# One operation of twenty chunks, not two of ten, for spreading rows by type in the relational layers

**Profiler page.** How to read it: one execution, slowest core, us unless ns; L and a number is a source line. 1 busy time by engine, 2 the same in 40 slices (tenths; PEclk the granted TensorE clock), 3 DMA queues, 4 the chain that set the end, 5 groups by cost and what they waited for, 6 DMA issues and landing times.

```text
span 6227.9 us, 79202 instructions
## 1 busy us (share of the span) xinstructions
PE 4099.9 (66%) x24589; PEld 2748.5 (44%) x24589; DVE 4948.9 (79%) x7870; ACT 2436.9 (39%) x3724; POOL 2107.3 (34%) x1922
## 2 busy tenths in 40 slices
PE   2633333336776888888888855549998999766665
PEld 1422222223334333333333322228887888755555
DVE  8577777774433999999999988988884777499998
ACT  1167777782111233323333221226664666411111
POOL 3677777720001555555555545620000000000000
PEclk6555555557885888888888877779997999755555
DMA  1111111120000111111111111126552222133332
GB/s 40 29 47 29 27 28 27 30 71 2 1 1 12 45 47 47 43 47 47 47 46 44 46 28 27 27 79 176 177 179 76 90 90 92 57 127 129 134 128 95
DMA packets 202993, 391.54 MB, mean 63 GB/s; under 512 B 72643, under 2 KB 117334, under 8 KB 202095
## 3 DMA queue, kind: packets, MB, share of 16 engines
q1 hardware_dynamic: 140895, 364.98, 18.2%
q0 software_dynamic: 61712, 21.50, 2.9%
HBM read 267.74 MB, written 125.06 MB: 63 GB/s over the span
## 4 chain that ended last, share of the span: by engine, by line
PE 39%; DVE 27%; issue 18%; POOL 12%; ACT 3%; DMA 1%; DVEq 0%; SPq 0%; ACTq 0%; POOLq 0%
POOL sorted_d L658 12%; PE ps L1057 10%; PE ps L1027 8%; DVE arena L1725 5%; PE ps L857 5%; PE ps L917 4%; PE ps L1094 3%; PE ps L1003 3%; DVE arena L1747 2%; DVE arena L1736 2%; DVE arena L1597 2%; DVE arena L1754 2%; PE ps L790 1%; DVE arena L1763 1%; DVE arena L1737 1%
## 5 line engine op out<-in xcount | busy, mean ns | idle before, releaser
L668 POOL DMA_INDIRECT arena<-h_tab,arena x808 | 888.8, 1100 | 1364.4 <-DMA h_tab<-nodes 682.4
L917 PE MATMUL ps<-arena,ident 128*128 128x512 f32 x1616 | 910.9, 713 | 108.4 <-DVE arena L1754 108.4
L658 POOL DMA_INDIRECT sorted_d<-arena x808 | 861.1, 1066 | 303.3 <-issue 255.4
L1307 ACT CAST arena<-arena 128x2560 f32<-128x2560 bf16 x150 | 725.5, 4837 | 420.9 <-DVE arena L1866 420.9
L1057 PE MATMUL ps<-arena 128*128 128x128 f32 x6000 | 785.0, 288 | 9.2 <-issue 1.6
L1027 PE MATMUL ps<-arena 128*128 x6000 | 550.1, 205 | 290.7 <-issue 232.5
L1057 PEld LDWEIGHTS ps<-arena 128*128 128x128 f32 x6000 | 730.5, 200 | 23.8 <-issue 13.8
L1597 DVE TENSOR_TENSOR arena<-arena,ps 128x128 f32 x1500 | 429.1, 286 | 246.3 <-PE ps L828 81.0
L1027 PEld LDWEIGHTS ps<-arena 128*128 128x128 bf16 x6000 | 431.5, 105 | 422.8 <-issue 332.2
L1725 DVE TENSOR_TENSOR arena<-ps,arena 128x1024 f32<-128x1024 f32 (+1 forms) x504 | 574.1, 1187 | 32.1 <-PE ps L898 16.7
L828 PE MATMUL ps<-arena 128*128 128x128 bf16 x1500 | 229.0, 308 | 504.2 <-DVE arena L1576 441.7
(11 more groups left out here) (378 smaller groups left out, 6616.1 us busy)
## 6 DMA issues: line engine op xcount, KB each, us to landing
arena<-rows_d SPq DMA_DIRECT2D x150, 640.0 KB, 5.1
arena<-onehots_d SPq DMA_DIRECT2D x150, 640.0 KB, 3.9
onehots_d<-arena SPq DMA_DIRECT2D x75, 640.0 KB
comb_d<-arena SPq DMA_DIRECT2D x101, 384.0 KB, 2.8
feat_d<-nodes SPq DMA_DIRECT2D x101, 200.0 KB
arena<-feat_d SPq DMA_DIRECT2D x101, 200.0 KB
arena<-h_tab,arena POOLq DMA_INDIRECT x983, 2.7
sorted_d<-arena POOLq DMA_INDIRECT x808
```

What stands on the lines that cost most here:

```text
L658: g.indirect_dma_start(sorted_d, bass.IndirectOffsetOnAxis(idx[:, c:c + 1], axis=0), rec[:, s, t, :], None).then_inc(S(f"scattered{t % 2}" ...
L668: g.indirect_dma_start(hsrc[:, t % 3, s, :], None, h_tab[0], bass.IndirectOffsetOnAxis(from_i[:, c:c + 1], axis=0)).then_inc(S(f"hsrc_in{t ...
L917: mm = pe.matmul(ps[:, 4, :], ident[:, :], terms[:, t % 2, slot, :], start=slot == 0, stop=slot == SLOTS - 1)
L1307: a.copy(ohe[:, n % 2, :, :], ohe_b[:, n % 2, :, :].rearrange("p e c -> p c e")).then_inc(S("ohe_widened"), 1)
```

**Timings so far.**

| | before |
|---|---|
| median of 3 executions | 6230.41 us |
| the profiled execution, its own time | 6229.83 us |
| its span | 6227.9 us |
| TensorE (PE) busy | 4099.9 us, 66% |
| VectorE (DVE) busy | 4948.9 us, 79% |
| ScalarE (ACT) busy | 2436.9 us, 39% |
| L1899 DVE, spread by type | 300 operations, 447.8 us, 1493 ns each |
| L1896 DVE, sum of three parts | 300 operations, 197.1 us, 657 ns each |
| L1057 PE, scatter | 6000 records, 785.0 us, 288 ns each |
| L1027 PE, gather (third and fourth layer together) | 6000 records, 550.1 us, 205 ns each |

**Reference program.**

```python
def rgcn_conv(x, src, dst, edge_type, W, root, bias):
    num_nodes = x.shape[0]
    x_src = x[src]                                   # 16 features of each edge's source
    msg = jnp.zeros((src.shape[0], W.shape[2]), x.dtype)
    for r in range(NUM_RELATIONS):                   # 8 types
        msg = msg + jnp.where((edge_type == r)[:, None], x_src @ W[r], jnp.zeros((), x.dtype))
    cnt = jnp.zeros((num_nodes, NUM_RELATIONS), x.dtype).at[dst, edge_type].add(1.0)
    norm = 1.0 / jnp.maximum(cnt[dst, edge_type], 1.0)
    agg = jax.ops.segment_sum(msg * norm[:, None], dst, num_segments=num_nodes)
    return agg + x @ root + bias
...
h = rgcn_conv(embed, src, dst, edge_type, W1, root1, b1)
h = jax.nn.relu(h)
h = rgcn_conv(h, src, dst, edge_type, W2, root2, b2)
```

**Patch.** DVE spreads all twenty chunks of a unit in one operation after both halves are summed; TensorE's scatter of either half waits for it.

```diff
@@ TensorE
                         if u:
-                            pe.wait_ge(S("spread_made"), 2 * (n - 1) + half + 1)
+                            pe.wait_ge(S("spread_made"), n)
                             pe.wait_ge(S("ohe_widened"), n)
@@ DVE, in `for half in range(2)`, then behind it
                         done(v.tensor_reduce(got[:, n % 2, 0, cols, :],
                                              ps[:, 7, 0:SPLIT * 3 * CH].rearrange("p (c q k) -> p c k q", c=SPLIT, q=3), AX.X, ALU.add),
                              "rows_summed", 2 * n + half + 1)
-                        v.tensor_tensor(spread[:, n % 2, cols, :].rearrange("p c (r k) -> p c r k", r=REL),
-                                        bc(rel_type[:, u * UCH + half * SPLIT:u * UCH + (half + 1) * SPLIT, :].unsqueeze(3), [P, SPLIT, REL, CH]),
-                                        bc(got[:, n % 2, 0, cols, :].unsqueeze(2), [P, SPLIT, REL, CH]),
-                                        ALU.mult).then_inc(S("spread_made"), 1)
+                    v.tensor_tensor(spread[:, n % 2, :, :].rearrange("p c (r k) -> p c r k", r=REL),
+                                    bc(rel_type[:, u * UCH:(u + 1) * UCH, :].unsqueeze(3), [P, UCH, REL, CH]),
+                                    bc(got[:, n % 2, 0, :, :].unsqueeze(2), [P, UCH, REL, CH]),
+                                    ALU.mult).then_inc(S("spread_made"), 1)
```

**Predicted.** TensorE was taken to set the pace in both relational layers, with a DVE-gather loop limiting the first after the change. 6230 + 37 (first layer) + 5 (second) = 6272 us; predicted 6270 us, between 6235 and 6300.

**After the run.** Run time went up by 1.6%.

The changed kernel takes 6330.4 us (median; 6323.57 to 6332.77), against 6230.5 us in the runs beside it: a ratio of 1.0158, with a 95% interval of 1.0141 to 1.0176. It is slower by 100 us. The span of the profiled execution is 6330.9 us, 103 us more than before.

What follows compares the result with a forecast made beforehand.

Steps and rivals of the forecast that it cites:

- TensorE sets the pace before, and DVE's saved starts are off the path: Both relational layers: TensorE busy 507.50 of 562 and 522.88 of 586 us; 150 saved DVE starts give back next to nothing.
- A round through the gather bank becomes the limit in the first layer: First layer: sums, spread, one-hots and late gather close a loop through the only gather bank, 7.9 against 7.49 us on average.
- The round is about 7.9 us: First layer's loop: 6.5 us on DVE, with hand-overs of 0.15, plus 1.39 us for a gather that finds TensorE waiting.
- the strongest way to an unchanged time: Late gather, weights ready behind the scatter, takes half a microsecond, not 1.39; time stays 6230 us; within 0.2% given chance 0.22.
- The loss is 0.5 us per unit, 37 us: First relational layer: the loop of 7.9 us against 7.49 us on average costs 0.5 us per unit, 37 us in all.
- Units slower than the round keep their time: First relational layer: units already slower than 7.9 us lose nothing from the change.
- The second layer loses 5 us, in its quick units only: Second layer lacks the source one-hot (0.8 us): loop 7.1 us, below its mean pace; only quick units lose, some 5 us.

**Why the prediction was right in direction and wrong in size.**

The main cause of the measured outcome is the order on DVE. With the whole spread behind the second sum, sum, spread, one-hots and the next unit's first sum form one round with TensorE's gather, because there is a single PSUM bank for gathered rows. In the first layer that round is 8.1 us, where TensorE's quick units took 7.17 us. Moving two operations of ten chunks behind the second sum, with nothing else changed, gave 6338.6 us against 6228.4 us before. Changing TensorE's wait alone gave 6229.7 us.

- *TensorE sets the pace before, and DVE's saved starts are off the path.* Right. DVE is busy 0.16 us less per unit (2.826 us against 2 x 1.493), and the kernel is slower by 100 us. Once DVE is in the round, the second start costs: with two operations in the new order the kernel took 8 us more than with one.

- *A round through the gather bank becomes the limit in the first layer.* Right: in the changed kernel DVE goes from the sum of half 1 to the sum of the next half 0 without a wait in every unit, and no unit takes less than 7.99 us, where 60 of 74 did before. An idle DVE operation of 0.88 us added to the second layer's round raised its quick units from 7.36 to 8.05 us, those of the first layer being at 8.09 us. Taking both one-hots out of the round, with the twenty-chunk operation kept, brought the second layer back to 547.0 us for 74 units, as before the change.

- *The round is about 7.9 us.* Nearly: 8.1 us. In a quick unit of the changed kernel the hand-over from sum to late gather took 0.34 us and from gather to sum another 0.11, not 0.15 for all hand-overs. The gather took 1.36 us, as forecast; the strongest way to an unchanged time, a late gather of half a microsecond, did not come in the first layer.

- *The loss is 0.5 us per unit, 37 us.* This term was mis-sized: it is 55 us, as 60 quick units went from 7.17 to 8.09 us. About 12 us of the difference are the round's 8.1 us in place of 7.9. The rest is the mean: the round was set against 7.49 us, which contains 14 long units of 8.81 us. Set against each unit of before, a floor of 7.9 us gives 44 us.

- *Units slower than the round keep their time.* Wrong, and this is the largest term of the miss: the forecast let nothing change but the round, and put the clock at nothing. The granted clock fell to half (1.2 GHz) 31 times in the first layer and 21 times in the second, against 13 and 13. A scatter of ten chunks that meets such a fall takes 3.5 to 4.1 us instead of 2.5, and every long unit (over 8.35 us) holds a stretch at half clock. In the first layer 18 units more became long, at 9.01 instead of 8.09 us (17 us), and the 14 long ones grew by 0.20 us each (3 us). With the 55 us this makes the 75 us measured.

- *The second layer loses 5 us, in its quick units only.* Wrong: 27 us. Its quick units went from 7.15 to 7.36 us (0.21 x 62, 13 us), 8 units more became long, at 8.83 instead of 7.36 us (12 us), and the long ones grew by 0.18 us (2 us). The round of 7.1 to 7.2 us was right, and so was that only few units lie under it: 18 of 74 took 6.6 to 6.9 us before, and none is under 7.19 us now. A floor there gives 9 us of the 13; the stretch of 586 us that was read for this layer begins 36 us ahead of it.

The forecast was 6270 us, with 6300 us as its upper bound, and 6330.4 us were measured. By the rows above its sum lacked 60 us: 34 for the clock in both layers, 18 for the round in the first and 8 for the quick units of the second.

What the clock costs apart from the round is reckoned from these rows, not shown by a run of its own. The 26 added falls go with the round. They came with the change (31 and 21) and with the order alone (30 and 22), seven more came in the second layer with the idle operation, and that layer was back at 13 with both one-hots out of the round. The Trainium skill, page "TensorE: Matmul & The Clock Gate", section "A second HAM failure mode: psum-queue depth-cycling", tells of a kernel with bf16 matmuls cycling through PSUM banks in which frequent short idles between groups of matmuls make the clock swing between its two levels. The trace here agrees in kind, with other matmuls and no idle of TensorE over about 1.1 us in the first layer: 31 falls against 13.

Left open: why removing the destination one-hot from the first layer's round won only 30 of its 75 us. A longer pause of TensorE ahead of the gather of half 0 (up to 1.85 us instead of 0.8) took its place in many units, while transfers ran, and makes 26 of the 44 us that are left; 26 falls against 13 came with it. With both one-hots out of the round these pauses reached 2.8 us. That the register reads wait for the transfers is argued from the coincidence and was not tried.

**What to carry to other kernels.**

An operation that runs while its engine waits anyway is free, and merging it with its twin to save a start can move it to where all wait for the engine. Before joining two halves, write down the round of waits through the scarcest buffer (here one PSUM bank) and add up what would stand in it: that sum, set against the time of each iteration and not against the mean, is the price. Look at several iterations, too: here every fourth was 0.6 us quicker than its neighbours. And where a change lengthens the time between TensorE's heavy groups, count the falls of the granted clock as part of the price.

**What the runs showed of the hardware that was not expected.**

- A change that only makes TensorE's small gathers later and slower brought more than twice the time at half clock to one layer: 56 us before and 118 us after, for the same matmuls. Over the kernels, the first layer had 13, 26, 31, 42 and 71 falls, as the mean time from the end of an f32 scatter to the start of the next went through 1.10, 1.26, 1.42, 1.61 and 1.84 us, by late gathers, by longer pauses or by added small matmuls. The kernel with the order alone had 30 falls at 1.45 us. No run changed that time alone.
- Zero-weight bf16 matmuls between scatters did not keep the clock up: it fell in nearly every unit (71 falls in 75 units, 254 us of 752 at half clock).
- TensorE's pause ahead of a unit's first gather is 0.78 us in three units of four and 0.12 us in every fourth, before the change. It reached 2.8 us when the DMA engines were at 0.8 to 1.1 of their time. Busy DMA engines are not its only cause: behind ten added small matmuls it was 1.34 us with the DMA engines quiet.
- Ten gather matmuls take 0.41 us when they queue behind a scatter and 1.34 us when their bank comes free late, even where TensorE shows no idle time ahead of them.
